# Router rank in one VectorE pass per tile, its weight column from ScalarE, and the sum of squares by two adds

## What was changed

The rank becomes one pass per tile: each weight of the row, less the row's own weight, is compared with a matrix that holds 0 for rows that come earlier and the least normal number for the others, and the comparisons are summed in the same instruction. So the two counts, their sum and the wait between them are gone. The column wcol is now made by ScalarE from wsum, with the bias, just before it makes wrow, and VectorE's step q_route_col is gone from its list; the order of the other steps stays. The sum of squares becomes an add of two halves of 128x512 in place, a semaphore, and an add of 128x256.

```diff
-        earlier = sb("earlier", [P, U, N])
+        tie_gap = sb("tie_gap", [P, U, N])
...
-                nc.gpsimd.affine_select(out=earlier[:], in_=earlier[:], compare_op=ALU.is_gt, fill=0.0, base=0,
+                nc.gpsimd.affine_select(out=tie_gap[:], in_=tie_gap[:], compare_op=ALU.is_gt, fill=LEAST, base=0,
                                         pattern=[[P, U], [-1, N]], channel_multiplier=1)
...
             def q_route(b):
                 act.wait_ge(S["w_ps"], b)
+                before(act, S["x2_ready"], b)
+                nc.scalar.activation(wcol[:], wsum[:], ACT.Identity, bias=c_route[:, 0:1])
                 nc.scalar.activation(wrow[:], Q0[:, 0:N], ACT.Identity, bias=c_route[:, 0:1])\
                     .then_inc(S["wrow_ready"], 1)
...
-            def q_route_col(b):
+            def q_rank(b):
 
                 v.wait_ge(S["wrow_ready"], b)
-                for u in range(U):
-                    last = nc.vector.scalar_tensor_tensor(out=junk[:, u * P:(u + 1) * P], in0=wrow[:, u * P:(u + 1) * P],
-                                                          scalar=1.0, in1=ident[:], op0=ALU.mult, op1=ALU.mult,
-                                                          accum_out=wcol[:, u:u + 1])
-                last.then_inc(S["wcol_ready"], 1)
-
-            def q_rank(b):
-
-                v.wait_ge(S["wcol_ready"], b)
                 spare = gsq[:, :, :].rearrange("p (a c) r -> p a (c r)", a=4)
                 for u in range(U):
-                    nc.vector.tensor_scalar(spare[:, 2 * u, :], wrow[:], wcol[:, u:u + 1], None,
-                                            ALU.is_gt, ALU.add, accum_out=above[:, u:u + 1])
-                    last = nc.vector.scalar_tensor_tensor(out=spare[:, 2 * u + 1, :], in0=wrow[:],
-                                                          scalar=wcol[:, u:u + 1], in1=earlier[:, u, :],
-                                                          op0=ALU.is_equal, op1=ALU.mult,
-                                                          accum_out=ties[:, u:u + 1])
-                last.then_inc(S["counts_ready"], 1)
-                v.wait_ge(S["counts_ready"], b)
-                nc.vector.tensor_tensor(rank[:], above[:], ties[:], ALU.add).then_inc(S["rank_ready"], 1)
+                    last = nc.vector.scalar_tensor_tensor(out=spare[:, u, :], in0=wrow[:], scalar=wcol[:, u:u + 1],
+                                                          in1=tie_gap[:, u, :], op0=ALU.subtract, op1=ALU.is_ge,
+                                                          accum_out=rank[:, u:u + 1])
+                last.then_inc(S["rank_ready"], 1)
                 v.wait_ge(S["rank_ready"], b)
...
             def m_sq(b):
 
                 v.wait_ge(S["sq_ready"], b)
-                nc.vector.tensor_reduce(yss[:], ysq.rearrange("p k n -> p n k"), AX_X, ALU.add)\
-                    .then_inc(S["yss_ready"], 1)
+                nc.vector.tensor_tensor(ysq[:, 0:2, :], ysq[:, 0:2, :], ysq[:, 2:4, :], ALU.add).then_inc(S["sq_half"], 1)
+                v.wait_ge(S["sq_half"], b)
+                nc.vector.tensor_tensor(yss[:], ysq[:, 0, :], ysq[:, 1, :], ALU.add).then_inc(S["yss_ready"], 1)
```

More of the change, by code:

```diff
@@ L17 @@
 NEG = 9.0e15
+LEAST = 2.0 ** -126
 GELU_CUBE = 0.044715
@@ L28 @@
 STEPS = {
[L29 to L60, removed]
+    "tensor": [('q_gather', 3), ('b_att', 2), ('m_cum_col', 5), ('q_ffn1.0', 3), ('b_res', 2), ('q_ffn1.1', 3), ('a_mlp1.0', 1), ('a_mlp1.1', 1), ('m_xrow', 5), ('m_cb', 5), ('a_fc.0', 1), ('a_fc.1', 1), ('q_ffn2', 3), ('a_bcast', 1), ('m_turn', 4), ('q_scatter', 3), ('m_y.0', 5), ('m_y.1', 5), ('a_att.0', 1), ('g_turn', 3), ('a_att.1', 1), ('g_proj', 3), ('m_out', 5), ('g_bcast', 3), ('m_ss', 5), ('a_uturn', 1), ('m_dt', 4), ('q_route', 2), ('a_mlp2', 1), ('m_z', 4), ('g_pturn', 3), ('b_proj', 1), ('m_xbc_a', 4), ('b_bcast', 1), ('m_xbc_b', 4), ('m_da', 4), ('a_turn', 0), ('g_att', 3), ('b_pturn', 1)],
@@ new lines @@
+    "vector": [('g_stats', 4), ('a_probs', 2), ('g_norm', 4), ('m_y.0', 6), ('a_att', 2), ('m_y.1', 6), ('q_norm', 3), ('g_proj', 4), ('m_sq', 6), ('q_route', 3), ('a_elu_c', 2), ('g_mask', 4), ('m_ms', 6), ('a_uturn', 2), ('g_lrelu', 4), ('m_dt', 5), ('a_norm', 1), ('g_max', 4), ('m_out', 6), ('q_rank', 3), ('m_gate', 5), ('b_proj', 2), ('b_mask', 2), ('b_lrelu', 2), ('b_max', 2), ('g_pturn', 4), ('m_scan', 5), ('m_conv_b.0', 5), ('b_pturn', 2), ('m_conv_b.1', 5), ('g_elu_b', 4), ('m_conv_b.2', 5), ('m_cum_col', 5), ('b_elu_c', 2), ('b_x1', 2), ('q_gelu_a', 3), ('m_silu', 5), ('g_x3', 4), ('q_stats', 2), ('a_stats', 0), ('q_gelu_b', 3), ('m_stats', 4), ('m_cb', 5), ('a_fc', 1), ('m_norm', 4), ('q_ffn2', 3), ('m_mix.0', 5), ('a_fcol', 1), ('m_mix.1', 5), ('q_scatter', 3), ('a_maxima', 1), ('q_x2', 3)],
@@ new lines @@
+    "scalar": [('a_att', 1), ('m_gated', 5), ('a_elu_b', 1), ('g_proj', 3), ('q_route', 2), ('m_dt_exp', 4), ('g_exp', 3), ('a_mlp2', 1), ('m_z', 4), ('b_proj', 1), ('g_pturn', 3), ('m_xbc_a', 4), ('m_xbc_b', 4), ('b_exp', 1), ('g_att', 3), ('b_pturn', 1), ('g_elu', 3), ('q_gather', 2), ('b_att', 1), ('b_elu_b', 1), ('a_turn', 0), ('m_silu', 4), ('q_gelu_a', 2), ('a_mlp1', 0), ('m_decay.0', 4), ('q_gelu_c', 2), ('m_decay.1', 4), ('m_xrow', 4), ('a_factors', 0), ('a_fcol', 0), ('g_turn', 2), ('m_turn', 3)],
@@ L61 @@
+    "gpsimd": [('a_norm', 0), ('q_norm', 2), ('g_norm', 3), ('q_turn', 2), ('m_rms', 5), ('m_dt_log', 4), ('m_da', 4), ('m_turn', 4), ('m_norm', 3), ('m_xrow', 4)],
+    "sync": [('a_load', 0), ('a_residual', 2), ('m_store', 6), ('m_spread', 5)],
 }
@@ L195, in gnn_ffn_mamba_kernel @@
         junk = sb("junk", [P, N])
-        above = sb("above", [P, U])
-        ties = sb("ties", [P, U])
         rank = sb("rank", [P, U])
@@ L261, in gnn_ffn_mamba_kernel @@
             g_h_ps g_hp g_fc g_fb_ps g_sc g_lr g_nmax g_pr g_pT_ps g_pT g_rr g_y_ps g_ea g_eb g_ue
-            wsum_ready w_ps wrow_ready wcol_ready counts_ready rank_ready pick_ready sel_ps sel_ready
+            wsum_ready w_ps wrow_ready rank_ready pick_ready sel_ps sel_ready
             up_ps ga_ready gsq_ready gq_ready gt_ready gl_ready yff_ps yff_ready sc_ps xs_ready
@@ L267, in gnn_ffn_mamba_kernel @@
             cb_ps cb_ready z_ps tz_ready gz_ready xr_ps xr_ready xdt_ready fall_ready dec0_ready dec1_ready mix_ready
-            y_ps ysum yg_ready sq_ready yss_ready ss_ps ms_ready da_ready rms_ready out_ps x3b_ready x4_ready"""
+            y_ps ysum yg_ready sq_ready sq_half yss_ready ss_ps ms_ready da_ready rms_ready out_ps x3b_ready x4_ready"""
         S = {name: sem(name) for name in NAMES.split()}
@@ L348, in _ @@
                 nc.gpsimd.memset(causal[:], 1.0)
-                nc.gpsimd.memset(earlier[:], 1.0)
+                nc.gpsimd.memset(tie_gap[:], 0.0)
                 nc.gpsimd.memset(power[:], -0.5)
@@ L1135, in _ @@
                 g_pturn=rowsum("g"), b_elu_c=elu_max("b", A2, ec, "b_ec"), g_elu_b=g_elu_b,
-                b_x1=b_x1, g_x3=g_x3, q_route=q_route, q_route_col=q_route_col, q_rank=q_rank,
+                b_x1=b_x1, g_x3=g_x3, q_route=q_route, q_rank=q_rank,
                 q_gelu_a=q_gelu_a, q_gelu_b=q_gelu_b,
```

## The program it belongs to

```python
weights = (jnp.einsum('bsd,do->bso', x, wr) + br)[..., 0]
_, idx = jax.lax.top_k(weights, k)          # k = 128, the first 127 are used
sel_idx = idx[:, :kk]
sel = jnp.take_along_axis(x, sel_idx[:, :, None], axis=1)
h = jax.nn.gelu(jnp.einsum('bkd,dh->bkh', sel, w1) + b1)
y = (jnp.einsum('bkh,hd->bkd', h, w2) + b2) * w_sel[..., None]
processed = jnp.zeros_like(x).at[batch_idx, sel_idx].set(y)
```

```python
Y = Y * jax.nn.silu(z)
Y = Y * jax.lax.rsqrt(jnp.mean(Y * Y, axis=-1, keepdims=True) + EPS) * norm_w
out = Y @ W_out
return out @ W_lin + b_lin
```

## Baseline

| what | before |
|---|---|
| median of 3 runs (lowest to highest) | 3889.12 us (3888.59 to 3889.54) |
| profiled execution, its span | 3887.89 us, 3886.2 us |
| busy TensorE, VectorE, ScalarE, GpSimd | 94%, 80%, 61%, 26% of the span |
| mean granted TensorE clock | 0.982 |
| chain that ended last, by engine | TensorE 68%, VectorE 22%, ScalarE 5%, issue 4% |
| TensorE idle before the turn of u (L1209), in total | 40.4 us, put down to VectorE's u (L875) |
| VectorE sum of squares (L1109), 64 times | 128.3 us, 2005 ns each |
| VectorE rank passes (L985 and L987), 128 times each | 60.6 and 61.7 us, 474 and 482 ns each |
| VectorE weight column (L975), 128 times | 32.3 us, 290 ns each |
| reading one accumulator after such a pass, 384 times in those three lines | 83 to 84 ns each |
| sum of counts (L993), 64 times | 10.3 us, 160 ns each |

### Profiler output for the unedited kernel

The page is one execution under the profiler, slowest core; times in us unless marked ns, Lnnn a source line. Parts: engine busy times, 40 slices in busy tenths (PEclk is TensorE's granted clock), DMA queues, the critical chain, the costliest instruction groups (busy, mean ns, idle before and its releaser), DMA issues.

```text
span 3886.2 us, 64302 instructions
## 1 busy us (share of the span) xinstructions
PE 3668.9 (94%) x21016; PEld 3171.3 (82%) x21016; DVE 3107.9 (80%) x8243; ACT 2355.4 (61%) x5250; POOL 1002.1 (26%) x1817
## 2 busy tenths in 40 slices
PE   3789999999999999999999999999999999999985
PEld 2578888888888888888888888888888888888864
DVE  2358888888888888888888888888888888888875
ACT  1246666666666666666666666666666666666654
POOL 0012223223222222322322222232232222223222
PEclk8889999999999999999999999999999999999987
DMA  3000010010011001001001100100100110010000
GB/s 92 11 23 28 30 38 27 30 38 33 24 38 38 27 30 38 27 30 38 32 25 38 38 27 30 38 27 30 38 31 26 38 38 27 30 38 27 30 28 30
DMA packets 73763, 126.85 MB, mean 33 GB/s; under 512 B 9984, under 2 KB 64128, under 8 KB 65536
## 3 DMA queue, kind: packets, MB, share of 16 engines
q1 hardware_dynamic: 73728, 126.42, 9.6%
HBM read 109.10 MB, written 17.30 MB: 33 GB/s over the span
## 4 chain that ended last, share of the span: by engine, by line
PE 68%; DVE 22%; ACT 5%; issue 4%; DVEq 0%; POOL 0%; DMA 0%; POOLq 0%
PE A L1179 12%; PE M L1315 7%; PE A L1199 6%; PE A L1217 6%; PE Q L1303 6%; PE M L1349 6%; PE A L1264 3%; DVE yss L1109 3%; PE A L1226 3%; PE Q L1226 3%; PE Q L1264 3%; DVE u L875 3%; DVE ga_ L1003 2%; PE A L1209 2%; DVE acc L1050 2%
## 5 line engine op out<-in xcount | busy, mean ns | idle before, releaser
L1179 PE MATMUL A<-w_fc,o1T 128*128 128x256 f32 (+1 forms) x2048 | 460.9, 383 | 3.7 <-ACT o1T L619 3.7
L1179 PEld LDWEIGHTS A<-w_fc,o1T 128*128 128x128 f32 x2048 | 382.5, 189 | 65.0 <-ACT o1T L619 5.3
L535 POOL TENSOR_TENSOR var_m<-mv_m,epsilon 128x2 f32<-128x2 f32 x64 | 12.5, 195 | 1414.5 <-DVE mv_m L818 1414.5
L786 ACT ACTIVATE dec<-cumB,cumcol 128x256 f32<-128x256 f32 (+1 forms) x1024 | 366.3, 443 | 0.0
L1041 DVE SCALAR_TENSOR_TENSOR acc<-M,w_conv,acc 128x255 f32<-128x255 f32 (+2 forms) x768 | 315.0, 470 | 0.0
L1315 PE MATMUL M<-xT_m,w_in 128*128 128x256 f32 x1280 | 297.5, 379 | 0.9 <-DVE tz L1083 0.8
L1199 PE MATMUL A<-h,low 128*128 128x257 f32 (+1 forms) x1024 | 256.6, 395 | 22.5 <-DVE low L859 14.0
L1315 PEld LDWEIGHTS M<-xT_m,w_in 128*128 128x128 f32 x1280 | 237.8, 190 | 32.2 <-DVE tz L1083 2.1
L1296 PE MATMUL Q<-selT,w_up 128*128 128x128 f32 x2048 | 249.5, 275 | 0.9 <-ACT selT L722 0.9
L1217 PE MATMUL A<-e,w_mlp 128*128 128x256 f32 x1024 | 242.8, 391 | 1.5 <-DVE e L883 1.5
L1303 PE MATMUL Q<-w_down,gsq 128*128 128x256 f32 x1024 | 237.0, 385 | 7.1 <-DVE gsq L1014 7.1
(11 more groups left out here) (236 smaller groups left out, 8901.8 us busy)
## 6 DMA issues: line engine op xcount, KB each, us to landing
cumB<-cum_dram SPq DMA_DIRECT2D x64, 1024.0 KB, 4.7
x_in<-in_x SPq DMA_DIRECT2D x64, 256.0 KB, 2.8
x<-in_x SPq DMA_DIRECT2D x64, 256.0 KB, 3.0
out<-x3b SPq DMA_DIRECT2D x64, 256.0 KB, 2.9
w_mlp<-in_L_gnn_mlp_w SPq DMA_DIRECT2D x2, 512.0 KB, 5.6
w_fc<-in_L_gnn_W_fc SPq DMA_DIRECT2D x2, 512.0 KB, 6.3
w_up<-in_L_ffn_w SPq DMA_DIRECT2D x1, 1024.0 KB, 10.1
w_down<-in_L_ffn_w SPq DMA_DIRECT2D x1, 1024.0 KB, 11.3
```

The lines of the kernel that those rows point to most:

```text
L786: last = nc.scalar.activation(dec[:, h, :], columns[:, h, :], ACT.Relu, bias=cumcol[:, i, h:h + 1], scale=-1.0)
L1179: last = nc.tensor.matmul(rows1(half, u, 2), o1T[:, k, u * P:(u + 1) * P], w_fc[:, k, half, 0:D + 2 * i], start=(k == 0), stop=(k == KH - 1))
```

## Timing with the edit

The kernel now needs 1.0% less time.

The changed kernel takes 3848.15 us (median of 4 runs, 3846.59 to 3849.22), beside 3888.91 us for the kernel before (median of 4 runs): 40.8 us less, a ratio of 0.9895 with a 95% interval of 0.9878 to 0.9912.

A forecast was written before the change was run, and what follows sets the result against it. TensorE, busy 94% of the span, bounds the kernel; removing its 0.49 us wait for u in some 62 turns gives 30 us, 33 us with the end turns, so 3856 us, 8 in 10 between 3840 and 3872.

The forecast's parts named there:

- That the gain lies in the sum of squares and nowhere else: Ahead of u, two adds replace 1.93 us by about 1.12 us; the rank and column passes count as nothing.
- the lighter rank: Behind u on VectorE, rank and column passes save about 2.1 us a turn, counted as nothing; the chain runs on TensorE.
- the prediction's 2.1 us: VectorE's forecast saving per turn from the rank and column passes, which come after u.
- That the gain is capped by TensorE and ScalarE: At u: ScalarE's input allows about 0.7 us at most; TensorE's idle 0.49 us goes whole, and no more.
- The size of the wait: TensorE idles 0.49 us before it turns u; over some 62 full turns, 30 us.
- the ends: Turns at either end of the loop, where less work overlaps: a few us more, making 30 us into 33 us.
- The price of the first add: First of two adds in VectorE's sum of squares, ahead of u: about 0.69 us by the nearest shape.
- The margin of 0.25 us: VectorE's slack at u: u ends at about 2035.7, while TensorE works until 2035.97.
- ScalarE's extra column: ScalarE's added tiny pass costs about 0.21 us, in a stretch that the chain does not cross.

## Afterwards

### Why the prediction was right, and where its sizes were off

The main cause: the kernel is bound by TensorE, and in 60 of the 64 turns TensorE stood still for u because VectorE, which works in the order of its list, made u only after it had summed the squares. Two adds instead of one reduce bring u about 0.65 us sooner, and the whole wait, 0.63 us a turn or 38 us in all, goes. The change of the sum of squares alone took the kernel from 3887.6 to 3848.6 us (ratio 0.9898), as much as the full change did (0.9895); the turn of the loop fell from 57.17 to 56.54 us in both.

**That the gain lies in the sum of squares and nowhere else: right.** The prediction counted the lighter rank as nothing, because it comes behind u, where the chain runs on TensorE. With the rank and the weight column alone the kernel took 3885.4 us beside 3887.6 (ratio 0.9985 to 1.0003). VectorE was busy 97.3 us less, which is 1.5 us a turn (the prediction's 2.1 us add up records that overlap), and waited 102.7 us more for ScalarE at the gate that follows. The engine's share of busy time fell from 80 to 78% and nearly nothing came of it.

**That the gain is capped by TensorE and ScalarE: right.** The prediction said that the wait is removed whole, and no more. With VectorE's first add left out as well (two of the four blocks were not summed), the kernel took 3849.1 us: VectorE then waited 0.65 us for ScalarE's exponential, and the turn of the loop stayed within 0.01 us of what it was.

**The size of the wait: too small.** This is the term that was mis-sized. The prediction took 0.49 us, the idle time that the trace records between the end of TensorE's four small matmuls and the turn of u, and got 30 us for 62 turns, 33 us with the ends; measured were 40.8 us. The record of the four matmuls is 0.50 us long, but 0.14 us of it overlap the next matmul when that doesn't have to wait: after the change the turn of u starts 0.36 us behind their start. So the wait cost 0.99 - 0.36 = 0.63 us a turn, and 60 turns of that are 38 us. The other four turns, the first ones, keep their wait. The remaining 2.7 us of the 40.7 us between the two spans lie ahead of the fourth turn of u and behind the last, near the 3 us that the prediction had put at the ends; what makes them up wasn't taken apart. The page of the profile says the same: TensorE's idle time before u fell by 29.4 us, and its busy time by 10.3 us, although it ran the same 21,016 matmuls. The kernel with one pass of 0.33 us added ahead of u says it from the other side: 0.18 us of idle time were recorded, and the turn grew by 0.32 us.

The overlap could have been read before the change, one step earlier, from the two small matmuls ahead of the four:

```profile
2035.25 0.38 PE L1147 MATMUL Q<-ident,fc_g 128*128 128x128 f32 x2
...
2035.47 0.50 PE L1401 MATMUL M<-ones,yss 128*128 128x1 f32 x4
```

Their record is 0.38 us long, and the next matmul starts 0.22 us after they do.

**The price of the first add: too low, without harm.** It was estimated at 0.69 us from an add of the same shape elsewhere, and took 0.89 us, since GpSimd adds x and its norm (xs) beside it. With GpSimd's sum moved behind the turn of u the add took 0.68 us, and a kernel that pays for VectorE's time in this place (it has one more pass ahead of u) got 12.8 us faster (from 3866.9 to 3854.2 us). The Trainium skill has the rule in "SBUF — State Buffer", section "SBUF: two separate sides": VectorE and GpSimd share a pair of ports under an exclusive lock, which a VectorE instruction with two SBUF inputs contends for against a GpSimd instruction that reads SBUF. The runs agree with it in that the add with two inputs is slowed by 0.2 us, while the reduce before, with one input and GpSimd's sum beside it in 61 of the 64 turns, lay between 1977 and 2023 ns in all of them. That the add waits and isn't merely slower, as a lock would have it, is shown in the last section. The Trainium skill's formula for a float32 add in "VectorE: DVE Perf Modes", section "The TRN2 errata", gives 691 ns for 512 elements; the 692 ns of this kernel's gating multiply, and the 683 ns of the add without GpSimd beside it, agree.

**The margin of 0.25 us: not there.** The prediction had u end at about 2035.7 in the turn that it read, and TensorE busy until 2035.97. But TensorE could take up the turn of u 0.36 us after its small matmuls began, at 2035.83, and in that turn it began 0.05 us behind u's end, so u had to end by 2035.78. With u 0.65 us sooner it ends at 2035.76, just in time. The first add's price has hardly a part in this: ScalarE's exponential let u start no more than about 0.65 us sooner, however early VectorE was free, as the kernel without the first add shows. What that price took was the slack of VectorE itself: one more pass of 0.33 us ahead of u cost nearly its full length, 18.3 us, and 12.8 us less once the first add ran without GpSimd beside it. By that, a sum of squares that took longer still would have given back a part of the gain.

**ScalarE's extra column: right that it is off the chain.** It took 0.30 us, not the estimated 0.21 us, and the kernel with it and without the new sum of squares wasn't slower than before.

### What to carry to other kernels

When the bounding engine waits, price the wait from start to start of its own instructions on both sides, with and without the wait, since the idle time between two records leaves out what would have overlapped. Where no row shows the same instructions without a wait, a neighbour that runs on does. Then look at which engine ends second and third at the same place: the gain ends there, and passes taken away elsewhere on the waiting engine only turn into more waiting. A pass on VectorE with two SBUF inputs is priced from a row that has the same neighbour on GpSimd.

### What the runs showed of the hardware

An add of 128x512 float32 in place took 0.68 to 0.69 us alone, and 0.90 us where the last 0.35 us of GpSimd's sum of the same size over SBUF ran beside it. The half-size add in the same place, in the kernel that sums two of the four blocks, took 0.62 us, and 0.425 us alone. One late turn of the changed kernel has a longer overlap (timeline):

```profile
3705.78 1.30 POOL L516 TENSOR_TENSOR xs<-x,xn_q 128x512 f32<-128x512 f32 x1 [4.51 <-DVE xn_q L800]
3706.18 1.45 DVE L1069 TENSOR_TENSOR th<-th 128x512 f32<-128x512 f32 x1 [0.34 <-ACT th L768]
```

Here 0.90 us of GpSimd's sum run beside the add, 0.55 us more than in the other turns, and the add's record is 0.55 us longer. An add that ran on at a lower rate would lose only a part of the overlap. So the add stands still while the sum runs, all but about 0.14 us of the overlap; the half-size add, with 0.89 us of overlap in its own late turn, took 1.17 us and gives the same 0.14 us. The reduce over 1024 elements, with 0.89 us of the same GpSimd sum beside it in that turn of the kernel before, took 1.98 us, as it did without any.
